# Issuing the weighting matmuls of an attention for two units of keys together

### What is the reference?

```python
h = layernorm(x)
c_q, c_kv = h @ w_down_q.T, h @ w_down_kv.T            # latent, 64 wide
q = rope(heads(c_q @ w_up_q.T)); k = rope(heads(c_kv @ w_up_k.T))
v = heads(c_kv @ w_up_v.T)
attn = softmax(einsum('bhqd,bhkd->bhqk', q, k) * scale)
out = einsum('bhqk,bhkd->bhqd', attn, v) @ w_out.T + x
```

### Which lines change?

The weighting is no longer issued in every unit for the unit two before it. It is issued in every odd unit, for the units three and two before it, one behind the other. Each unit's products, their order in the sum and their buffers stay the same.

```diff
-                if n >= 0 and u >= 2:
-                    weigh(n, u - 2)
-                elif n > 0:
-                    weigh(n - 1, UNITS - 2 + u)
+                if u % 2 and UNITS * n + u >= 3:
+                    for before in (3, 2):
+                        weigh(*divmod(UNITS * n + u - before, UNITS))
                 work_in(3 * u + 2)
         for u in (UNITS - 2, UNITS - 1):
             weigh(PAIRS - 1, u)
```

### Where does the old version spend its time?

One profiled execution on the slowest core, in us unless ns is written; L12 is line 12 of the kernel. 1 busy time (PEld: TensorE's weight loads), 2 busy tenths in 40 slices (PEclk: granted clock), 3 DMA queues, 4 the chain that ended last, 5 costly groups with the idle time before them and its releaser, 6 DMA issues. The chain is left out here.

```text
span 690.1 us, 6910 instructions; the slowest of 8 cores (677.0 to 690.1 us)
## 1 busy us (share of the span) xinstructions
PE 615.5 (89%) x2302; PEld 268.7 (39%) x2302; DVE 431.7 (63%) x814; ACT 281.4 (41%) x462; POOL 328.2 (48%) x158
## 2 busy tenths in 40 slices
PE   1766998899899999989999998999998798899895
PEld 0434333343343333334333432333433455544453
DVE  7658579469368657734774773446116857788466
ACT  2546343334334434333434443233453321678721
POOL 9300948646666865763586586346791400000000
PEclk9957999699999999986999999599999889999999
DMA  7093612710460180081008107000000000000000
GB/s 209 30 199 119 147 62 61 171 61 0 113 171 1 34 211 31 0 189 59 12 8 180 58 0 167 17 0 1 1 1 0 1 0 1 0 1 1 1 1 15
DMA packets 15957, 40.27 MB, mean 58 GB/s; under 512 B 3617, under 2 KB 6049, under 8 KB 15922
## 3 DMA queue, kind: packets, MB, share of 16 engines
q1 hardware_dynamic: 15922, 39.83, 23.2%
HBM read 6.20 MB, written 0.26 MB: 9 GB/s over the span
## 5 line engine op out<-in xcount | busy, mean ns | idle before, releaser
L575 POOL TENSOR_TENSOR prob_sum<-prob_sum,probs 128x1024 f32<-128x1024 f32 x92 | 239.9, 2608 | 115.4 <-ACT probs L649 111.6
L721 DVE TENSOR_REDUCE maxima<-ps_p 128x1 f32<-128x512 f32 x224 | 148.7, 685 | 155.6 <-PE ps_p L867 155.2
L649 ACT ACTIVATE probs<-ps_s 128x512 f32<-128x512 f32 x256 | 147.0, 597 | 214.0 <-PE ps_s L829 211.8
L837 PE MATMUL ps_o<-probs,v_tm 128*64 128x512 f32 x512 | 145.9, 650 | 0.3 <-ACT o_raw L618 0.3
L828 PE MATMUL ps_s<-q_hi_twice,k_hi_lo 128*128 128x512 f32 x256 | 127.6, 498 | 6.1 <-DMA q_lo_shift<-shift_fm 3.1
L867 PE MATMUL ps_p<-k_hi_lo,q_hi_twice 64*128 64x512 f32 x224 | 106.3, 533 | 9.3 <-DMA k_hi_lo<-swapped 9.1
L829 PE MATMUL ps_s<-q_lo_shift,k_hi_one 128*128 128x512 f32 x256 | 106.4, 416 | 0.0
L828 PEld LDWEIGHTS ps_s<-q_hi_twice,k_hi_lo 128*128 128x128 f32 x256 | 50.3, 196 | 106.3 <-ACT probs L649 66.9
L867 PEld LDWEIGHTS ps_p<-k_hi_lo,q_hi_twice 64*128 64x128 f32 x224 | 39.1, 196 | 119.7 <-issue 97.9
L575 POOL TENSOR_TENSOR prob_sum<-probs 128x1024 f32<-128x1024 f32 x16 | 39.4, 2461 | 73.9 <-ACT probs L649 73.9
L1702 POOL TENSOR_TENSOR rest_fm<-h_fm_e,x_fm 128x256 f32<-128x256 f32 x2 | 1.4, 726 | 131.4 <-DVE h_fm_e L1731 131.4
(11 more groups left out here) (274 smaller groups left out, 649.0 us busy)
## 6 DMA issues: line engine op xcount, KB each, us to landing
swapped<-rot SPq DMA_DIRECT2D x30, 256.0 KB, 2.4
q_hi_twice<-swapped SPq DMA_DIRECT2D x28, 256.0 KB, 4.4
k_hi_lo<-rot SPq DMA_DIRECT2D x16, 256.0 KB, 5.9
q_lo_shift<-rot SPq DMA_DIRECT2D x16, 256.0 KB, 6.9
k_hi_lo<-swapped SPq DMA_DIRECT2D x14, 256.0 KB, 5.4
k_hi_one<-swapped SPq DMA_DIRECT2D x14, 256.0 KB, 7.5
q_hi_twice<-q_hi_twice SPq DMA_DIRECT2D x4, 256.0 KB, 4.1
x_tm<-in_x SPq DMA_DIRECT2D x2, 256.0 KB, 2.9
```

What stands on the lines that cost most here:

```text
L575: pool.tensor_tensor(prob_sum[c][:], first[:], probs[u % 4][:], ALU.add).then_inc(added, 1)
L649: act.activation(probs[u % 4][:, h], ps_s[:, i % BANKS], ACT.Exp, scale=DH ** -0.5).then_inc(exp_done, 1)
L721: dve.tensor_reduce(maxima[:, c, j:j + 1], ps_p[:, bank], AX.X, ALU.max).then_inc(prep_read[bank], 1)
L837: last = pe.matmul(ps_o[own[h], :], t.v_tm[:, k], probs[u % 4][:, h], start=(k == 0), stop=(k == TT - 1))
```

### How long did it take before?

| what | us |
|---|---|
| median of 3 timed executions (692.06 to 698.37) | 695.71 |
| span of the profiled execution, slowest core (core 4) | 690.1 |
| TensorE busy with matmuls in it | 615.5 (89%) |
| VectorE busy | 431.7 (63%) |
| GpSimd busy | 328.2 (48%) |
| ScalarE busy | 281.4 (41%) |
| weighting matmuls (line 837, 512 records) | 145.9 |
| score matmuls (lines 828 and 829, 256 each) | 127.6 and 106.4 |
| maxima matmuls (line 867, 224) | 106.3 |

### What was expected?

TensorE was taken to set the pace in the first attention; 16 us from pairing, 6 us from filled waits and 2 us from the clock made 24 us saved, hence 672 us, range 659 to 685 us.

### What happened to the run time?

Run time went down by 4.6%.

The change makes the kernel faster: 662.93 us median (661.99 to 665.12) against 697.04 us, a ratio of 0.9535 with a 95% interval of 0.9489 to 0.9582, or 29 to 36 us. Executions in the slower state, in which one die ran disturbed or which lay over 1.5% above the fastest of their kernel, are left out of every ratio in this document, though not out of the medians. The profiled execution of after took 662.32 us; its spans by core lie between 653.0 and 660.5 us (before 677.0 to 690.1 us), their mean granted clocks between 0.941 and 0.954 (before 0.919 to 0.941).

What follows compares the result with a forecast made beforehand.

Steps and rivals of the forecast that it cites:

- a stretch at the low clock that disappears with a shorter wait: TensorE after a long wait for the keys: 14 us at clock 0.50 might disappear, worth 7 us, counted as 2.
- The direct saving: First attention: 128 weightings make 64 pairs, fewer changes of matmul kind save about 0.25 us each, 16 us in all.
- The waits were to shrink: TensorE's five 1.8 us and five 1.1 us waits, for keys and turned maxima, each shrink about 0.6 us, some 6 us.
- VectorE and GpSimd have room at this pace: First attention: these engines, like ScalarE's exponentials, keep up with TensorE's new order; no cost was put in the sum.
- The strongest way to the other side: Four score products, three banks: TensorE waits for exponentials; at 0.5 us per pair of units (32 us), time about 704 us.

### Why was the prediction right in its total and wrong in its parts?

The forecast was 672 us (659 to 685), a gain of 24 us; the kernel took 662.93 us, and the ratio of 0.9535 means 32 us on 695. The direction and the range held. Of the sum, one term was far too small and another too large, so that the total came as near as it did was partly luck.

- The gain has two causes of about the same size: TensorE lost less to its low clock, and its matmuls in the new order, shorter waits included, took less time at either clock. Taking span times (1 minus the granted clock) as the time lost to the clock, over the whole kernel and on the mean of the cores, eight executions of before lost 41.1 to 52.8 us (mean 46.3) and the four of the change 33.4 to 34.0 us (mean 33.7), some 13 us; the rest of the span fell from 637.8 to 623.2 us, some 15 us. The slowest core, which sets the time, lay 8.9 us above the mean of the cores before and 4.6 us after; that is the remainder.
- The clock is the cause that the forecast nearly missed. Before, TensorE waited in each pair of heads for the transfers of the keys, 1.1 to 3.2 us. In the five pairs of heads between the second and the seventh transpose of the maxima (line 909, counted from the first after 60 us; 302.3 us before, called the middle stretch here) its granted clock fell to 0.50 at each of the 16 waits of 2.48 us or more, on all cores, and at 7 of the 24 shorter ones: on core 4 two pairs of heads ran at a mean clock of 0.87 and 0.82 and took 65.73 and 67.02 us instead of 57 us. The change puts one weighting more between the last scores of a pair of heads and that wait. With that weighting alone moved the kernel took 675.65 us as the median of all its executions, a ratio of 0.962; with four useless matmuls put into the wait and no other change in the work it took 681.68 us, a ratio of 0.983. The time lost to the clock in the middle stretch fell from 18.2 us to 4.3 and 3.7 us in these two on the mean of the cores, and to 3.8 us with the whole change. With all weightings paired except those around the waits, the low stretches came as often and were shorter, 7.6 instead of 12.8 us on the mean, and 12.0 us were lost.
- The prediction named this mechanism, a stretch at the low clock that disappears with a shorter wait, and sized it at 2 us of at most 7. It measured 14.4 us in the middle stretch. This is the step that failed: the prediction went by one stretch of one core, while every core lost clock in two to four of the five pairs of heads.
- The Trainium skill says the same of the cause, on the page TensorE: Matmul & The Clock Gate, under HAM oscillation: TensorE that waits for a transfer between bursts goes back to the lower clock and starts the next burst slowly. The trace agrees where the clock falls to 0.50 behind waits for the keys. It is no fixed rule here: with the weightings of units 10 and 11 alone moved, one core kept the full clock after a wait of 2.72 us and another lost 8.3 us after one of 1.05 us. What decides between them stays open.
- The direct saving was put at 0.25 us for each of 64 pairs, 16 us. Where only scores and weightings alternate it held. Timeline of TensorE in the last pair of heads, core 4, two units from one line to the next, before:

```profile
514.94 1.08 PE L837 MATMUL ps_o<-probs,v_tm 128*64 128x512 f32 x4
519.23 1.08 PE L837 MATMUL ps_o<-probs,v_tm 128*64 128x512 f32 x4
```

and after:

```profile
485.82 1.94 PE L837 MATMUL ps_o<-probs,v_tm 128*64 128x512 f32 x8
489.86 1.94 PE L837 MATMUL ps_o<-probs,v_tm 128*64 128x512 f32 x8
```

4.29 us became 4.04 us. Where maxima and projections stand in between it was less: in a pair of heads of the middle stretch at the full clock TensorE's busy time fell from 54.75 to 53.27 us, 0.19 us for each of its eight pairs. The prediction applied the saving of the one part to the whole.

- The page TensorEngine Tiling (Array Packing) of the Trainium skill, under Key Properties, says that a change of the tiling mode lets TensorE run empty first. The trace agrees: a score behind a score costs 0.24 us, behind a weighting or a maximum 0.34 us.
- The waits were to shrink by 0.6 us each, some 6 us. On core 4, from 130 to 480 us, that for the turned maxima fell from 1.06 to 0.21 us, that for the keys by 0.34 us on the mean of five (9.1 to 7.4 us), 5.7 us together, so the term held in its sum. What it left out are the waits for banks that the new order brings: 3.2 us for banks that VectorE has not read yet and 0.7 us for banks that ScalarE has not copied yet, in the same window. "VectorE and GpSimd have room at this pace" put them at nothing. With the weightings of units 14, 15 and 0 to 9 alone in pairs, TensorE was busy for 1.2 us less in a pair of heads at the full clock (54.75 to 53.53 us) and idle for 0.8 us more, and 0.4 us of gain was left.
- In the pair of heads below, the wait for the keys shrank by 0.17 us only, because the transfers of the keys start when the sync queue is through with the transfer of the turned maxima: from their first issue to the first maximum it is 8.03 us before and 8.06 us after.

Queue of the sync engine, before, core 4 (start, duration, line, transfer):

```profile
358.31 1.43 SPq L524 DMA_DIRECT2D q_lo_shift<-shift_fm  x2
360.64 1.17 SPq L497 DMA_DIRECT2D q_hi_twice<-swapped  x2
```

and after, core 4:

```profile
348.71 1.42 SPq L524 DMA_DIRECT2D q_lo_shift<-shift_fm  x2
350.24 1.17 SPq L497 DMA_DIRECT2D q_hi_twice<-swapped  x2
```

Before, 0.90 us lay between the end of the first and the start of the second, in which the queue waited for the last scores; after, 0.11 us. The maxima that these transfers release start at 368.67 and 358.30 us. Here TensorE's earlier scores no longer bring the keys sooner.

- The strongest way to the other side, waits for exponentials because four score products follow each other with three banks, did not come: none is listed from 130 to 480 us.

In the profiled executions the order and the waits together gave 9.6 us in the middle stretch, 1.8 us in the pair of heads before it and 3.0 us behind it, 14 us where 22 were forecast; the clock gave 14.4 us in the middle stretch and 1.5 us before it where 2 were forecast. The start of the attention, from 60 us to the first of these transposes, took 2.0 us more, with 2.9 us more lost to the clock.

### What carries over to other kernels?

Before sizing a change of TensorE's order, add up on every core what the low granted clock costs and look which waits stand ahead of the low stretches; a matmul moved into such a wait can be worth more than its own length: here a weighting of 1.0 us moved into each of five waits took 14 us of clock loss off a core. Price a saving at a change of matmul kind separately for each mix of work, and set against it the waits for banks that the denser order brings. To test whether a wait costs clock, fill it with matmuls that nobody reads and look at the time.

### What did the runs show of the hardware that was not expected?

- Twenty extra matmuls, 0.23 us each, made a kernel faster by 1.1 to 2.3% (ratio 0.983).
- How long the clock stays low depends on what is issued behind the wait too. With the waits of before and the weightings of units 14, 15 and 0 to 9 in pairs, the low clock cost 3.4 to 5.3 us in a pair of heads that had it (a low stretch of 7.6 us on the mean), where in the kernel before it cost up to 12.1 us (12.8 us on the mean). Why the paired order brings the clock back sooner was not taken apart further.
- The same wait in the same program lowers the clock for longer on one core than on another: after 2.71 and 2.73 us for the keys of the last pair of heads, core 4 of the kernel before lost 12.1 us and core 2 only 1.7 us.
